# Local attention: denominators from a ones matmul, and the division moved to the output

## The edit

The step "divide" goes: DVE's sum and GpSimd's multiply are no longer made, and the turn waits for the exponentials alone. In the step "weigh" TensorE multiplies the turned exponentials by a 64-column block of ones, once for each half of the heads, into a side bank, so that each denominator stands in the 64 rows of its head. DVE inverts that bank into SBUF (it reuses the space of the masks) and multiplies the weighed sums by it on their way out of PSUM, which ScalarE copied before. The step list gives "weigh" a use of a side bank.

```diff
@@ layers_steps, counts_of
-            elif place == 3:
-                steps.append(("divide", j))
-                if turned < j:
-                    turn(1)
+            elif place == 3 and turned < j:
+                turn(1)
...
-"output": ["output", "side"],
+"output": ["output", "side"], "weigh": ["side"],
@@ buffers
-        negmax, den, rden = (sb(n, [BQ, 2, HEADS_AT_ONCE]) for n in ("negmax", "den", "rden_l"))
+        negmax, rden, ones64 = sb("negmax", [BQ, 2, HEADS_AT_ONCE]), masks_in[:].rearrange("p m k -> p (m k)"), sb("ones64", [P, DH])
@@ GpSimd
-                elif kind == "divide":
-                    j, = args
-                    _, queries, keys = block_cols(j)
-                    gp.wait_ge(rden_ready, j + 1)
-                    gp.wait_ge(probs_ready, j + 1)
-                    buf = probs[0:queries, j % PROB_BUFFERS, :, 0:keys]
-                    nc.gpsimd.tensor_tensor(buf, buf, rden[0:queries, j % 2, :].unsqueeze(2)
-                                            .to_broadcast([queries, HEADS_AT_ONCE, keys]), ALU.mult).then_inc(divided, 1)
@@ ScalarE
-                elif kind == "weigh":
...
-                    nc.scalar.activation(aoT[:, g, :, q0:q0 + queries],
-                                         sum_bank[:, 0:4 * queries].rearrange("p (c q) -> p c q", c=4), ACT.Copy).then_inc(aoT_ready, 1)
@@ TensorE
                 elif kind == "turn":
...
-                    pe.wait_ge(divided, j + 1 + 2)
+                    pe.wait_ge(probs_ready, j + 1)
...
                     pe.wait_ge(side_free[use % 2], use // 2 + 1)
+                    wait_free(pe, side_free, n["side"])
+                    for r in range(2):
+                        mm = nc.tensor.matmul(side(n["side"])[DH * r:DH * r + DH, 0:4 * queries].rearrange("p (c q) -> p c q", c=4), ones64[0:keys, :],
+                                              probsT[0:keys, j % 2, 4 * r:4 * r + 4, 0:queries], start=True, stop=True)
+                    mm.then_inc(side_full, 1)
                     pe.wait_ge(aoT_ready, j + 1)
@@ DVE
-                elif kind == "divide":
+                elif kind == "weigh":
                     j, = args
-                    _, queries, keys = block_cols(j)
-                    v.wait_ge(probs_ready, j + 1)
-                    nc.vector.tensor_reduce(den[0:queries, j % 2, :], probs[0:queries, j % PROB_BUFFERS, :, 0:keys], AX.X, ALU.add)\
-                        .then_inc(den_ready, 1)
-                    v.wait_ge(den_ready, j + 1)
-                    v.wait_ge(divided, j + 1)
-                    nc.vector.reciprocal(rden[0:queries, j % 2, :], den[0:queries, j % 2, :]).then_inc(rden_ready, 1)
+                    p, k = ITEMS2[j]
+                    q0, queries, _ = block_cols(j)
+                    v.wait_ge(aoT_ready, j + 1)
+                    v.wait_ge(side_full, n["side"] + 1)
+                    nc.vector.reciprocal(rden[:, 0:4 * queries], side(n["side"])[:, 0:4 * queries]).then_inc(side_free[n["side"] % 2], 1)
+                    v.wait_ge(side_free[n["side"] % 2], n["side"] // 2 + 1)
+                    v.wait_ge(weighed, j + 1 + 3)
...
+                    nc.vector.tensor_tensor(aoT[:, PHASES[p][2], :, q0:q0 + queries], sum_bank[:, 0:4 * queries].rearrange("p (c q) -> p c q", c=4),
+                                            rden[:, 0:4 * queries].rearrange("p (c q) -> p c q", c=4), ALU.mult).then_inc(aoT_ready, 1)
```

More of the change, by code:

```diff
@@ L897, in counts_of @@
 def counts_of(kind, *args):
-    return {"project": ["pair"], "gate": ["gate", "pair"], "gelu": ["gelu"], "squares": ["side"], "output": ["output", "side"],
+    return {"project": ["pair"], "gate": ["gate", "pair"], "gelu": ["gelu"], "squares": ["side"], "output": ["output", "side"], "weigh": ["side"],
             "mean": ["side"], "variance": ["side"], "values": ["side"], "normalise": ["ln"], "down": ["down", "side"]}.get(kind, [])
@@ L956, in windowed_layers @@
         qkcols, pairones, edge, qk_in, tables_in = (keep[k] for k in ("qkcols", "pairones", "edge", "qk_in", "tables_in"))
-        maskq = sb("maskq", [BQ, 1 + len(BORDERS), BK])
+        masks_in = sb("maskq", [P, 1 + len(BORDERS), BK])
+        maskq = masks_in[0:BQ]
         maskqb = sb("maskqb", [BQ, 1 + len(BORDERS), 4, BK], BF16)
@@ L982, in windowed_layers @@
         scores_full, lowered, probs_ready = sem("scores_full_l"), sem("lowered"), sem("probs_ready")
-        max_done, den_ready = sem("max_done"), sem("den_ready")
-        rden_ready, divided = sem("rden_ready_l"), sem("divided")
+        max_done = sem("max_done")
         turned_full, probsT_ready = sem("turned_full"), sem("probsT_ready")
@@ L1055, in load @@
                 if l == 0:
-                    sp.dma_start(maskq[:], io["windows"].rearrange("a q k -> q a k")).then_inc(maskq_in, 16)
+                    sp.dma_start(maskq, io["windows"].rearrange("a q k -> q a k")).then_inc(maskq_in, 16)
                 else:
@@ L1073, in _ @@
         def _(gp):
-            gp.nop().then_inc(divided, 2)
             for x in (xa[1], xb, gelu, hidden):
@@ L1080, in _ @@
             gp.wait_ge(maskq_in, 16)
-            nc.gpsimd.tensor_copy(maskqb[:], maskq[:].unsqueeze(2).to_broadcast([BQ, 1 + len(BORDERS), 4, BK]))\
+            nc.gpsimd.tensor_copy(maskqb[:], maskq.unsqueeze(2).to_broadcast([BQ, 1 + len(BORDERS), 4, BK]))\
                 .then_inc(masks_ready, 1)
@@ L1316, in _ @@
             nc.vector.memset(means[:], 1.0 / DIM)
+            nc.vector.memset(ones64[:], 1.0)
             nc.vector.memset(lncols[:, 0:1], EPS)
@@ L1373, in _ @@
                                             .to_broadcast([queries, HEADS_AT_ONCE, keys]), ALU.add).then_inc(lowered, 1)
-                elif kind == "divide":
+                elif kind == "weigh":
                     j, = args
-                    _, queries, keys = block_cols(j)
-                    v.wait_ge(probs_ready, j + 1)
-                    nc.vector.tensor_reduce(den[0:queries, j % 2, :], probs[0:queries, j % PROB_BUFFERS, :, 0:keys], AX.X, ALU.add)\
-                        .then_inc(den_ready, 1)
-                    v.wait_ge(den_ready, j + 1)
-                    v.wait_ge(divided, j + 1)
-                    nc.vector.reciprocal(rden[0:queries, j % 2, :], den[0:queries, j % 2, :]).then_inc(rden_ready, 1)
+                    p, k = ITEMS2[j]
[5 more added lines that the diff above has]
+                    v.wait_ge(weighed, j + 1 + 3)
+                    if p >= 2 and k == 0:
+                        v.wait_ge(xb_ready, p - 1)
+                    nc.vector.tensor_tensor(aoT[:, PHASES[p][2], :, q0:q0 + queries], sum_bank[:, 0:4 * queries].rearrange("p (c q) -> p c q", c=4),
+                                            rden[:, 0:4 * queries].rearrange("p (c q) -> p c q", c=4), ALU.mult).then_inc(aoT_ready, 1)
                 elif kind == "output":
```

## The computation

```python
def local_attention(q, k, v):          # windows of 32, each looks back one window
    ...
    sim = jnp.einsum('bhwie,bhwje->bhwij', bq, bk2) * QK_SCALE
    sim = jnp.where(mask, -jnp.finfo(sim.dtype).max, sim)
    attn = jax.nn.softmax(sim, -1)
    out = jnp.einsum('bhwij,bhwje->bhwie', attn, bv2)
    ...
for i in range(DEPTH):                 # DEPTH = 6, on (1, 2048, 128)
    x = attn_layer(shift_tokens(x), Wqkv[i], q_scale[i], k_scale[i], Wo[i]) + x
    x = ffn_layer(shift_tokens(x), ln_g[i], ln_b[i], W1[i], b1[i], W2[i], b2[i]) + x
```

## Where the time went without the edit

| | |
|---|---|
| time, median of 3 runs | 1192.53 us |
| the profiled execution | 1188.36 us, span of its slowest core 1186.6 us |
| busy share of the span | PE 82%, DVE 69%, ACT 51%, POOL 38% |
| instructions | PE 5604, DVE 1414, ACT 1272, POOL 454 |
| granted TensorE clock, mean of the core | 0.927 |

### Its profile

One profiled execution on the slowest core, in us unless ns is written; L12 is line 12 of the kernel. 1 busy time (PEld: TensorE's weight loads), 2 busy tenths in 40 slices (PEclk: granted clock), 3 DMA queues, 4 the chain that ended last, 5 costly groups with the idle time before them and its releaser, 6 DMA issues. The chain is left out here.

```text
span 1186.6 us, 17617 instructions; the slowest of 8 cores (1182.0 to 1186.6 us)
## 1 busy us (share of the span) xinstructions
PE 975.6 (82%) x5604; PEld 651.9 (55%) x5604; DVE 815.6 (69%) x1414; ACT 605.1 (51%) x1272; POOL 445.3 (38%) x454
## 2 busy tenths in 40 slices
PE   6659888988998899977888988888788888886875
PEld 2335445544554455525665866666566666664754
DVE  2756785678567857546786878787877777864672
ACT  3414344434443444435564766657676576564641
POOL 1203663366437635543341433233233232321220
PEclk9969899989998999989998999999999899997885
DMA  6174115311631253214000030003003002100000
GB/s 197 29 162 85 27 40 126 84 27 39 131 71 27 55 119 73 103 52 135 1 2 1 1 120 7 1 1 126 1 2 125 1 2 87 39 2 0 1 1 5
DMA packets 31579, 62.53 MB, mean 53 GB/s; under 512 B 7584, under 2 KB 17022, under 8 KB 27518
## 3 DMA queue, kind: packets, MB, share of 16 engines
q1 hardware_dynamic: 31488, 61.40, 19.9%
HBM read 29.79 MB, written 0.13 MB: 25 GB/s over the span
## 5 line engine op out<-in xcount | busy, mean ns | idle before, releaser
L422 ACT ACTIVATE pt<-ps 128x460 f32<-128x460 f32 (+3 forms) x256 | 129.9, 521 | 215.6 <-PE ps L555 139.4
L348 POOL TENSOR_TENSOR keysum<-pt,keysum 128x460 f32<-128x460 f32 (+3 forms) x148 | 167.4, 1131 | 117.7 <-ACT pt L422 108.1
L1094 POOL TENSOR_TENSOR rot<-parts 128x192 f32<-128x192 f32 (+6 forms) x192 | 113.4, 593 | 244.1 <-DVE qk L1360 123.3
L1351 DVE SCALAR_TENSOR_TENSOR parts<-ps,qkcols,shared_c 128x224 f32<-128x224 f32 (+12 forms) x384 | 140.5, 411 | 90.1 <-ACT square L1118 79.9
L669 DVE TENSOR_REDUCE mpart<-ps 128x1 f32<-128x1024 f32 (+3 forms) x128 | 140.1, 1117 | 86.1 <-PE ps L529 77.5
L1102 POOL TENSOR_TENSOR probs<-probs,rden_l 96x1024 f32<-96x1024 f32 (+4 forms) x50 | 86.8, 1736 | 178.0 <-DVE rden_l L1382 178.0
L1203 PE MATMUL ps<-xa,shared_b 128*128 128x224 f32 (+12 forms) x384 | 107.8, 364 | 38.8 <-DVE parts L1351 19.3
L554 PE MATMUL ps<-qx,kx 128*128 128x460 f32 (+3 forms) x256 | 116.2, 454 | 18.1 <-ACT qm L440 9.9
L573 PE MATMUL ps<-pt,vv 128*64 128x460 f32 (+3 forms) x512 | 112.5, 552 | 0.0
L529 PE MATMUL ps<-kx,qx 128*128 128x512 f32 (+3 forms) x256 | 89.5, 436 | 26.6 <-DMA km<-shared_a 9.6
L1210 PE MATMUL ps<-square,pairones 128*128 128x224 f32 (+12 forms) x384 | 101.2, 347 | 2.6 <-DVEq L1394 1.1
(11 more groups left out here) (148 smaller groups left out, 1761.2 us busy)
## 6 DMA issues: line engine op xcount, KB each, us to landing
kx<-shared_a SPq DMA_DIRECT2D x24, 256.0 KB, 3.0
kx<-shared_b SPq DMA_DIRECT2D x24, 256.0 KB, 3.4
km<-shared_a SPq DMA_DIRECT2D x24, 256.0 KB, 4.0
shared_b<-in_Wqkv SPq DMA_DIRECT2D x6, 1024.0 KB, 7.1
shared_a<-in_turned SPq DMA_DIRECT2D x6, 1024.0 KB, 9.4
qx<-shared_c SPq DMA_DIRECT2D x64, 64.0 KB, 2.8
wv_l<-in_Wqkv SPq DMA_DIRECT2D x6, 512.0 KB, 10.1
wo_l<-in_Wo SPq DMA_DIRECT2D x6, 512.0 KB, 11.3
```

What stands on the lines that cost most here:

```text
L348: nc.gpsimd.tensor_tensor(out, new, old, ALU.mult if first else ALU.add).then_inc(summed[False], 1)
L422: nc.scalar.activation(pt[:, (KB * n + kb) % PT_BUFFERS, q], score_bank(x)[:, q], ACT.Exp, scale=DH ** -0.5).then_inc(pt_ready, 1)
L1094: nc.gpsimd.tensor_tensor(rot[:, tile_no(p, i) % TILE_BUFFERS, 0:cols], parts[:, t % TILE_BUFFERS, 0, 0:cols], parts[:, t % TILE_BUFFERS, ...
L1351: ins = nc.vector.scalar_tensor_tensor(out=parts[:, t % TILE_BUFFERS, r, 0:cols], in0=src(use), scalar=qkcols[:, l % 2, k:k + 1], in1=tabl ...
```

## Timing with the edit

The kernel now needs 7.3% more time.

The changed kernel takes 1284.7 us (median of 4 runs) against 1197.5 us for the kernel before, measured beside it; the ratio is 1.0729 with a 95% interval of 1.0628 to 1.083. Against the 1192.53 us given at the start that is 92 us more, and by the ratio some 87. Some runs have one die at a lower clock than the other; the ratios leave them out, so a median can stand a little above what its ratio gives.

A forecast was written before the change was run, and what follows sets the result against it. TensorE and the DVE queue feeding it were taken to pace the local layers. TensorE's 37 us and DVE's 25 us, partly overlapping, were taken as about 40 us more: 1233 us, range 1194 to 1265.

The forecast's parts named there:

- The shares at the start: Local layers, about half the span: TensorE busy 85.5% and DVE 76.3% of the time, so these two pace an item.
- The price of the reciprocal: DVE, per item: 5 ns an element from reciprocals of one and eight, so about 1.8 us for 336 columns.
- What GpSimd's multiply cost DVE: Local layers: GpSimd's long multiply slows DVE instructions; its removal was credited with some 25 us of freed DVE time.
- TensorE's new work: TensorE, per item: two 64-column ones matmuls, 0.74 us a pair at 336 columns, 37 us in all.
- DVE's net busy time as the price: DVE pays 2.3 us for 1.3 us an item: 50 us over 50 items, about 25 us after the GpSimd credit.
- The side bank: Ones product holds one of two side banks until DVE has inverted it: a new wait for TensorE, no size given.
- The way to the other side: DVE's reciprocal takes about 0.5 us, DVE sheds some 40 us, kernel near 1180 us; faster by over 1%: chance 0.13.

## Afterwards

### Why the prediction named the side and missed the size

Forecast were 1233 us, 40 us more than before; measured were 1284.7 us, 92 us more, outside the range of 1194 to 1265. The main cause of the slowdown is the reciprocal over 264 to 384 columns in DVE's queue. With a plain copy in its place, and the multiply behind it by a constant of the same cost, the kernel took 1169.5 us against 1284.7 us, 0.980 of the kernel before in place of 1.073, or some 110 us less. All the rest of the change, its ones matmuls, its DVE multiply and what it removes, with a copy left in the reciprocal's place, is a gain of about 23 us. The direction was right in part by luck: most of the 40 us forecast stood on TensorE's ones matmuls, for which the runs show no cost in time, and little of it on the reciprocal's hold, which cost more than the whole loss.

- **The shares at the start.** The prediction read TensorE as busy 85.5% of the local layers and DVE 76.3%. These are mean microseconds in a stretch of 104.3 us; the shares are 82.0% and 73.1% (513.12 and 457.74 of 626 us). They are still the two busiest engines, and no term of the sum used the shares.
- **The price of the reciprocal.** The prediction took 5 ns a column from two tiny reciprocals, of one and eight columns, and so 1.8 us an item. It measured 2247 ns, 6.3 ns a column (2550 ns at 384, 1847 ns at 272), against about 1.1 ns for a plain copy (549 ns at 384, 430 ns at 272): 22 us too little over 50 items. Eight columns (199 ns) and 384 (2550 ns) lie on 6.25 ns a column; the reciprocal of one column, at 164 ns, lies 9 ns above that line, which is enough to flatten a slope taken from one to eight. The Trainium skill, "VectorE: DVE Perf Modes", section "First, the fixed hardware budget", says that the reciprocal runs as an iterative divide with a repeat count of 8. The trace agrees in so far as a column costs more than one pass; by the rows it is about six of a plain copy's (6.3 against 1.1 ns), not eight.
- **What GpSimd's multiply cost DVE.** The prediction credited DVE with 25 us, as GpSimd's long multiply had slowed it. The credit was right in kind and a little small: the rescaling fell from 81.5 to 67.9 us, the multiply of centred rows from 16.7 to 4.1 us and the feed-forward's product from 14.0 to 8.5 us, 32 us in these three groups.
- **TensorE's new work.** The ones matmuls take 39.3 us, forecast as 37. But the step that charged them as time failed: with the reciprocal copied over instead, the kernel takes 1169.5 us with the full ones and 1171.8 us with four columns of them. With the reciprocal in place, leaving nearly all of them out gave 1293.75 us at the fastest, against 1279.21. TensorE is idle 82 of the 606 us with the copy and the full ones, so it has room for them. With four columns its busy time fell by 11 us (524 to 513) and not by the 25 us taken off, at a clock of 0.92 against 0.94.
- **DVE's net busy time as the price.** This is the step that failed most. The prediction charged the reciprocal by what it adds to DVE's busy time, net of what goes, and let a part of that overlap with TensorE's work. DVE's busy time rose by 38 us (815.6 to 853.2) where 25 were forecast, yet exchanging the reciprocal took off some 110 us. A block of 2.25 us in a queue that runs in order delays each instruction behind it: the multiply that the output matmul waits for (TensorE idle 36.0 us there, 10.8 us with the plain pass), and at a layer's end the addition that the next layer's projections wait for (16.7 against 8.4 us). With the sums copied out by ScalarE, so that the outputs no longer stood behind the reciprocal and DVE was spared its multiply, the kernel took 1241.5 us.
- **The clock, which the prediction left out.** After such a wait of 3.68 us TensorE was granted 0.50, its 1.2 GHz, for the next 5.3 us, and a pair of matmuls of one shape took 0.64 us in place of 0.39. Over the local layers of one core the clock was 0.87 with the reciprocal and 0.94 with the copy, for the same work of TensorE: 569 against 524 us. Of the 111 us between these two stretches 66 are idle time of TensorE and 45 its slower work. The Trainium skill, "TensorE: Matmul & The Clock Gate", section "Part 1: The HAM clock gate", says that the throttled state is the default and that activity releases it. These rows agree: 0.50 after the wait, 0.98 in the 5.2 us that follow the busy 5.3 us.
- **The side bank.** The prediction named a new wait of TensorE for one of the two side banks, held until DVE has inverted it, and gave it no price. It exists and is the smaller part: 13.2 us of TensorE idle for the squares that wait for the inverse.
- **The way to the other side.** The prediction named, as the strongest way to a faster kernel, a reciprocal at the rate of a plain pass, and priced it near 1180 us; the copy in its place gave 1169.5 us.

Not settled: how the 66 us of idle time divide exactly among places, as a wait for several semaphores is put down to the last one alone. And no run kept the reciprocal in DVE's queue while freeing the side bank early: both the copy and the inverse on ScalarE shorten the two holds together, and that the queue is the larger is read from the waits.

### What to carry to other kernels

Before a division moves from a few sums to a replicated tile, take the price of DVE's reciprocal from a long one: here 2.55 us for 384 columns where a copy takes 0.55 us. The same idea with the inverse as logarithm and exponential on ScalarE, 0.93 us an item there, took 1174.6 us, 0.986 of the kernel before (0.980 to 0.992). Where two engines hand work to each other in order, price a long instruction by what waits behind it and by the TensorE clock that those waits lose, not by the change in busy time.

### What the runs showed of the hardware that was not expected

Taking work off a waiting TensorE need not save time. With the ones matmuls cut from 39.3 to 13.9 us and the reciprocal kept, the granted clock of the local layers fell from 0.87 to between 0.80 and 0.83 on the eight cores, TensorE's busy time stayed at 579 us against 576 on the slowest core, and the fastest run took 1293.75 us against 1279.21. That the clock fell because TensorE had less to do is the likely reading; no run isolates it. And GpSimd's 1.7 us multiplies had held up DVE's instructions with two SBUF operands, not those that read PSUM: without them the rescaling's mean fell from 446 to 372 ns and the feed-forward's product from 1163 to 705 ns, while the multiply from PSUM that makes the rotation's parts stayed at 411 ns.
